# An attention tower in fp32: input loaded once and turned on TensorE, second weight half loaded once, weight loads on a second DMA queue

## Chip, cores and metric

The kernel runs on the 8 cores of one Trainium2 chip, with no traffic between them: each core computes two of the sixteen batch entries. The metric is the device time of one execution in microseconds, that of the slowest core.

## What is computed

The input x is 16 x 750 x 192 in fp32. It is padded to 768 tokens, cut into segments of 128 and thinned to every second token, so that each core has 2 batches of 384 tokens: 3 tiles of 128 tokens, each with two segments of 64.

```
scores = einsum(xs, xs) / sqrt(192)          # inside a segment of 64 tokens
h  = softmax(scores) @ xs
y  = layernorm(h)                            # eps 1e-5, no gain
q, k, v = y @ Wq.T + bq, y @ Wk.T + bk, y @ Wv.T + bv      # 12 heads of 16
q = softmax(q over the 16 of a head);  k = softmax(k over all tokens)
h2 = h + (q @ (k.T @ v) / sqrt(16)) @ Wp.T + bp
out = h2 + tree(layernorm(h2))               # a binary tree of 21 nodes: sign picks the way, gelu weighs it
```

## The kernel before

The kernel is written as one instruction list for each engine, with semaphores between them; nothing is scheduled by a compiler. The order of an engine's work is the order of the calls at the end of its block: SyncE (L237), GpSimd (L260, calls from L318), ScalarE (L334, calls from L423), VectorE (L484, calls from L655), TensorE (L769, calls from L950). The two batches are 0 and 1, the tiles t are 0 to 2. The work of both batches is interleaved by hand.

**Loads.** SyncE issues eleven loads in a row (L240 to L250). x comes in two layouts: by channel, `x_ch`, 96 partitions with both halves of the 192 channels (288 KB a batch, in three pieces), and by token, `x_tok`, 128 partitions (288 KB a batch) with a column of ones behind the 192. The projection weights come as three pieces of 304 KB: channels 0 to 127 (`w_raw` 0), channels 128 to 191 twice over (`w_raw` 1), and once more with the bias rows (`rest_raw`). The small `w_in` is loaded by GpSimd (L262).

**First stage, per batch.** TensorE forms the scores of a segment from `x_ch` (L780), VectorE takes the maxima of the whole batch (L516) and subtracts them (L520), ScalarE takes the exponential of the batch (L339), TensorE transposes it (L788), ScalarE copies it into block form `seg_pt` (`blocks`, L345), and TensorE multiplies it with `x_tok` (`segment_values`, L816), the ones giving the sums. VectorE inverts them (L525), ScalarE scales into `h` (`tokens`, L366), and then come the statistics (L530 to L538), the reciprocal root on GpSimd (L311) and `y` on VectorE (L542).

**Projections.** y is transposed on TensorE (tile by tile in batch 0, L822 and L823; in one chunk in batch 1, L831), and split into a rounded high part (ScalarE, `round_first` L373, `round_second` L378, and a copy of the second, `repeat_second` L385) and the rest (VectorE, L552 and L557). The weights are split the same way: high by ScalarE (L350, and L356 for the copy with the bias), low by VectorE (L499) and GpSimd (L285). Five passes of these parts make q, v and the router (`queries_and_values`, L875, 416 columns) and the keys (`keys`, L857, 384 columns).

**After that** keys are exponentiated and transposed (L389, L882), multiplied with the values (L892), masked by head (L593), projected (L900), queries normalised and transposed (L232, L910), and `attention` (L922) adds the result to h. The tree and the store end the kernel. Before that, `project_router` (L805) folds the router into the output weights; it needs `wp_nat`.

**Fillers.** `keep_warm` (L947) issues matmuls of 512 columns whose result nobody reads; 18 of them stand ahead of the first projection.

```
round_weights: act.wait_ge((w_a_loaded, w_b_loaded)[c], 16)
round_rest:    act.wait_ge(rest_loaded, 16)
```

## Time and profile before

| what | value |
|---|---|
| three runs, us | 50.19, 50.93, 51.47 (median 50.93) |
| profiled execution, us | 49.79 |
| its span, slowest core, us | 48.2 (cores: 47.6 to 48.2) |
| busy share TensorE / VectorE / ScalarE / GpSimd | 84% / 68% / 49% / 28% |
| read from HBM by a core | 2.53 MB |

The profiled execution took 49.79 us, its slowest core 48.2 us from first to last instruction; the 1.59 us between lie outside of the instructions. Times in the timeline count from the start of the span. A busy duration includes an engine's latency, so two instructions in a row can overlap: the distance of their starts says what one of them costs in a row of them.

### The profile page before, as it was taken

The page shows a single profiled execution, that of the slowest core. Times are in us where ns is not written, and L with a number is a line of the kernel's source. Part 1 is how long each engine was busy: PE and PEld are TensorE (multiplying, and loading weights), DVE is VectorE, ACT ScalarE, POOL GpSimd, SP SyncE. Part 2 cuts the span into 40 slices and gives each one's busy share as a digit, 9 for nine tenths or more (in the row PEclk, how much of TensorE's full clock was granted, in tenths as well). Part 3 has the DMA queues.
Part 4 walks back from the last instruction along what each step waited for, and adds up shares of the span by engine and source line. Part 5 has one row for each costly group of instructions (what it writes and reads, how often), then busy time and mean ns, then how long its engine had stood idle before and what let it go on. Part 6 is the DMA issues. An engine that isn't in the chain of part 4 may idle for free.

```text
span 48.2 us, 1147 instructions; the slowest of 8 cores (47.6 to 48.2 us)
## 1 busy us (share of the span) xinstructions
PE 40.4 (84%) x266; PEld 29.4 (61%) x266; DVE 32.8 (68%) x134; ACT 23.7 (49%) x67; POOL 13.5 (28%) x36
## 2 busy tenths in 40 slices
PE   0889969916969969999999999999997999879700
PEld 0314615607456737889999999999995964326200
DVE  0784182036993799999999868278949899838610
ACT  1900030096985597008989897999052014183100
POOL 1673000000978004620001600000701787750000
PEclk9999999999999999999999999999999999999955
DMA  0189499999300000000000000000000000000183
GB/s 0 43 181 186 147 270 295 316 307 254 92 9 7 0 14 7 0 0 0 0 0 0 0 0 0 0 0 14 0 0 7 0 0 0 7 0 0 67 309 113
DMA packets 2502, 3.19 MB, mean 66 GB/s; under 512 B 240, under 2 KB 1792, under 8 KB 2496
## 3 DMA queue, kind: packets, MB, share of 16 engines
q1 hardware_dynamic: 2464, 3.10, 23.5%
q0 software_dynamic: 32, 0.02, 0.5%
q8 instruction: 2, 0.03, 0.3%
q14 instruction: 4, 0.03, 0.2%
HBM read 2.53 MB, written 0.59 MB: 65 GB/s over the span
## 4 chain that ended last, share of the span: by engine, by line
PE 47%; DMA 16%; issue 9%; SPq 9%; DVE 8%; ACT 3%; DVEq 0%; ACTq 0%
DMA wp_nat<-wp_nat_dram 16%; PE psum L875 13%; PE psum L857 7%; PE psum L922 5%; PE psum L892 4%; PE psum L900 3%; PE psum L941 2%; PE psum L882 2%; PE psum L910 2%; PE psum L947 2%; PE psum L805 2%; PE psum L831 2%; PE psum L931 2%; SPq L247 2%; SPq L245 1%
## 5 line engine op out<-in xcount | busy, mean ns | idle before, releaser
L947 PE MATMUL psum<-warm 128*128 128x512 bf16 x32 | 9.7, 424 | 1.4 <-DVE warm L486 1.4
L875 PE MATMUL psum<-w_hi,yt 128*128 128x416 f32 x18 | 5.7, 369 | 0.5 <-DVE yt L557 0.5
L922 PE MATMUL psum<-mix,q_ch 97*128 97x224 f32 (+1 forms) x24 | 5.2, 356 | 0.3 <-DVE mix L599 0.3
L232 POOL TENSOR_TENSOR q_norm<-q_exp,q_rsum 128x288 f32<-128x288 f32 x2 | 1.9, 958 | 12.0 <-DVE q_rsum L580 12.0
L947 PEld LDWEIGHTS psum<-warm 128*128 128x128 bf16 x32 | 2.9, 103 | 3.8 <-issue 1.9
L922 PEld LDWEIGHTS psum<-mix,q_ch 97*128 97x128 f32 (+1 forms) x24 | 4.3, 189 | 0.6 <-issue 0.6
L311 POOL TENSOR_TENSOR rstd<-var,minus_half 128x1 f32<-128x1 f32 x6 | 3.2, 544 | 4.0 <-DVE var L538 4.0
L875 PE MATMUL psum<-w_lo,yt 128*128 128x416 f32 x12 | 4.2, 353 | 0.0
L875 PEld LDWEIGHTS psum<-w_hi,yt 128*128 128x128 f32 x18 | 3.4, 188 | 1.2 <-issue 1.2
L285 POOL TENSOR_TENSOR w_lo<-rest_raw,rest_hi 128x608 fp32r<-128x608 f32 x1 | 1.5, 1472 | 7.9 <-ACT rest_hi L356 7.9
L816 PE MATMUL psum<-x_tok,seg_pt 128*128 128x193 f32 x12 | 2.5, 333 | 1.3 <-ACT seg_pt L345 1.3
L857 PE MATMUL psum<-yt,w_hi 128*96 128x384 f32 x12 | 3.5, 344 | 0.0
L780 PEld LDWEIGHTS psum<-x_ch 96*64 96x64 f32 x48 | 2.0, 150 | 2.3 <-issue 2.3
L411 ACT ACTIVATE gelu<-h,rstd 128x32 f32<-128x32 f32 x6 | 1.7, 314 | 3.2 <-POOL rstd L316 3.1
L816 PEld LDWEIGHTS psum<-x_tok,seg_pt 128*128 128x128 f32 x12 | 2.0, 190 | 2.0 <-issue 1.8
L366 ACT ACTIVATE h<-psum,seg_rz 128x192 f32<-128x192 f32 x6 | 2.4, 417 | 1.4 <-DVE seg_rz L525 1.4
L339 ACT ACTIVATE seg_p<-seg_p 128x192 f32<-128x192 f32 x2 | 0.7, 358 | 4.5 <-DVE seg_p L520 4.5
L857 PE MATMUL psum<-yt,w_lo 128*96 128x384 f32 x8 | 2.7, 338 | 0.0
L499 DVE TENSOR_TENSOR w_lo<-w_raw,w_hi 128x608 fp32r<-128x608 f32 x1 | 0.8, 791 | 2.8 <-ACT w_hi L350 2.8
L373 ACT ACTIVATE yt<-psum 128x128 fp32r<-128x128 f32 (+1 forms) x4 | 1.3, 326 | 2.8 <-PE psum L831 2.8
L406 ACT ACTIVATE q_ch<-psum 96x384 f32<-96x384 f32 x4 | 1.8, 479 | 1.7 <-PE psum L910 1.7
L350 ACT ACTIVATE w_hi<-w_raw 128x608 fp32r<-128x608 f32 x2 | 1.4, 710 | 2.4 <-DMA w_raw<-w_qkv_dram 2.4
(101 smaller groups left out, 97.1 us busy)
## 6 DMA issues: line engine op xcount, KB each, us to landing
w_raw<-w_qkv_dram SPq DMA_DIRECT2D x2, 304.0 KB, 7.0
x_tok<-x_tok_dram SPq DMA_DIRECT2D x2, 288.0 KB, 6.9
rest_raw<-w_rest_dram SPq DMA_DIRECT2D x1, 304.0 KB, 7.2
x_ch<-x_ch_dram SPq DMA_DIRECT2D x1, 288.0 KB, 4.9
out<-result SPq DMA_DIRECT2D x1, 288.0 KB, 2.2
x_ch<-x_ch_dram SPq DMA_DIRECT2D x1, 192.0 KB, 3.2
out<-result SPq DMA_DIRECT2D x1, 192.0 KB, 2.0
wp_ext<-wp_t_dram SPq DMA_DIRECT2D x1, 168.0 KB, 7.3
```

Of the source, the lines that this page charges most:

```text
L232: return vec.tensor_tensor(by_head(q_norm[b][:, :, half_heads]), by_head(q_exp[b][:, :, half_heads]), q_rsum[b][:, :, g * GH:(g + 1) * GH] ...
L311: nc.gpsimd.tensor_tensor(rstd1[b][:, t:t + 1], var1[b][:, t:t + 1], minus_half[:, t:t + 1], ALU.pow).then_inc(rstd1_done, 1)
L366: nc.scalar.activation(h[b][:, t, :], bank(H_BANKS[b][t])[:, 0:D], ACT.Copy, scale=seg_rz[b][:, t:t + 1]).then_inc(h_copied, 1)
L406: nc.scalar.activation(q_ch[b][0:CH, g, :], q_ch_ps(b, g), ACT.Copy).then_inc(q_ch_copied, 1)
L411: nc.scalar.activation(gelu[b][:, t, :], h2[b][:, t, D:XD], ACT.Gelu, scale=rstd2[b][:, t:t + 1]).then_inc(gelu_done, 1)
L780: last = nc.tensor.matmul(s_ps(b)[half(s), t, :], segment, segment, start=(c == 0), stop=(c == 1))
L816: nc.tensor.matmul(bank(H_BANKS[b][t])[:, 0:D + 1], seg_pt[b][:, t, :], x_tok[b][:, t, :], start=True, stop=True).then_inc(h_done, 1)
L857: last = nc.tensor.matmul(k_ps(b, g), w[:, a, at:at + CH], yt[b][:, c, :], start=(i == 0), stop=(i == len(passes) - 1))
L875: last = nc.tensor.matmul(qv_ps(b, t), yt[b][:, c, t * P:(t + 1) * P], w[:, a, 0:QVR], start=(i == 0), stop=(i == len(passes) - 1))
L892: last = nc.tensor.matmul(kv_ps(b)[:, g, :], vr_tok[b][:, t, heads], k_tok[b][:, t, heads], start=(t == 0), stop=(t == NT - 1))
L922: last = nc.tensor.matmul(bank(OUT_BANKS[b][t])[:, 0:XD], q_ch[b][0:k, g, t * P:(t + 1) * P], mix[b][0:k, g, :], start=(g == 0), stop=(g = ...
L947: nc.tensor.matmul(bank(free_bank)[:, 0:wide * P].rearrange("p (r c) -> p r c", c=P), still, still.unsqueeze(1).to_broadcast([P, wide, P]) ...
```

## The change

- `x_ch` is no longer loaded. SyncE loads `x_tok` of both batches first, then `w_in` and the three later weights. TensorE transposes x (`turn_input`: 6 transposes a batch), and ScalarE or VectorE copies it to `x_ch` (`input_by_channel`: three copies of 96 x 256 in batch 0; one of 256 and one of 512 in batch 1).
- Channels 128 to 191 of the weights are loaded once, with two bias rows (`w_b`, 80 rows, 190 KB); `w_a` is as before. ScalarE issues both at its start, ahead of its table load. The copy in the upper partitions is made by GpSimd, the split with the bias by VectorE (`keep_bias`).
- Scores, maxima, exponentials, transposes and blocks of batch 0 go tile by tile. The maximum is no longer subtracted by VectorE: it is scaled and given to the exponential as its bias, and ScalarE sums the exponentials (`accum_out`). The column of ones goes.
- Statistics and y are taken from the unscaled sums in PSUM, with eps scaled by the square of the sum; `h` is written later. The deviation that the router needs is multiplied by the reciprocal sum.
- Ahead of the first projection stand 12 fillers instead of 18.
- The orders of all engines change; scores of batch 1, the router and `segment_values` of batch 1 move behind work of batch 0.

```diff
-            sp.dma_start(x_ch[0][:, 0, :, :], x_ch_in[0, :, 0]).then_inc(x_ch_first_loaded, 16)
-            sp.dma_start(x_ch[0][:, 1:NT, :, :], x_ch_in[0, :, 1:NT]).then_inc(x_ch_loaded[0], 16)
-            sp.dma_start(x_ch[1][:, :, :, :], x_ch_in[1]).then_inc(x_ch_loaded[1], 16)
-            sp.dma_start(x_tok[0][:, :, 0:D], x_tok_in[0]).then_inc(x_tok_loaded[0], 16)
-            sp.dma_start(w_raw[:, 0, :], w_qkv_in[:, 0, :]).then_inc(w_a_loaded, 16)
-            sp.dma_start(rest_raw[:, :], w_rest_in).then_inc(rest_loaded, 16)
-            sp.dma_start(w_raw[:, 1, :], w_qkv_in[:, 1, :]).then_inc(w_b_loaded, 16)
-            sp.dma_start(x_tok[1][:, :, 0:D], x_tok_in[1]).then_inc(x_tok_loaded[1], 16)
+            sp.dma_start(x_tok[0][:, :, :], x_tok_in[0]).then_inc(x_tok_loaded[0], 16)
+            sp.dma_start(x_tok[1][:, :, :], x_tok_in[1]).then_inc(x_tok_loaded[1], 16)
+            sp.dma_start(w_in[:, :], w_in_leaf).then_inc(w_in_loaded, 16)
...
+            def repeat_second_weights():
+                pool.wait_ge(w_b_loaded, 16)
+                nc.gpsimd.tensor_copy(w_hi[B0:P, 1, :], w_b_raw[0:B0, :]).then_inc(w_high_repeated, 1)
+                pool.wait_ge(w_high_repeated, 1)
...
+                pool.wait_ge(bias_kept, 1)
+                nc.gpsimd.tensor_tensor(w_lo[0:B0 + BIAS_ROWS, 1, :], w_b_raw[:, :], w_b_hi[:, :].bitcast(F32), ALU.subtract).then_inc(w_low_b_done, 1)
...
-            def exponentials(b):
-                act.wait_ge(s_shifted, b + 1)
-                nc.scalar.activation(seg_p[b][:, :, :], seg_p[b][:, :, :], ACT.Exp, scale=SCALE).then_inc(seg_exp_done, 1)
-            def blocks(b):
+            def input_by_channel(b, part):
+                act.wait_ge(x_turned, parts_turned_before(b, part) + 1)
+                tiles = TURN_PARTS[b][part]
+                nc.scalar.activation(x_ch[b][:, tiles, :, :], x_ps(b, tiles), ACT.Copy).then_inc(x_ch_by_scalar, 1)
+            def exponentials(b, t):
+                act.wait_ge(s_bias_done, score_parts_before(b, 0 if b else t) + 1)
+                nc.scalar.activation(seg_p[b][:, t, :], s_ps(b, slice(t, t + 1))[:, 0, :], ACT.Exp,
+                                     bias=s_bias[b][:, t:t + 1], scale=SCALE,
+                                     accum_out=seg_z[b][:, t:t + 1]).then_inc(seg_exp_done, 1)
+            def blocks(b, part):
+                tiles = SCORE_PARTS[b][part]
                 act.wait_ge(seg_pt_cleared, b + 1)
-                act.wait_ge(seg_pt_done, b + 1)
+                act.wait_ge(seg_pt_done, score_parts_before(b, part) + 1)
                 for s in range(2):
-                    nc.scalar.activation(seg_pt[b][half(s), :, half(s)], seg_pt_ps(b)[:, :, half(s)], ACT.Copy).then_inc(seg_pt_copied, 1)
-            def round_weights(c):
-                act.wait_ge((w_a_loaded, w_b_loaded)[c], 16)
-                nc.scalar.activation(w_hi[:, c, :], w_raw[:, c, :], ACT.Copy).then_inc(w_high_done, 1)
-            def round_rest():
-                act.wait_ge(rest_loaded, 16)
-                act.wait_ge(rows_marked, 2)
-                nc.scalar.activation(rest_hi[:, :], rest_raw[:, :], ACT.Copy, scale=rounded_rows[:, 0:1]).then_inc(rest_high_done, 1)
+                    nc.scalar.activation(seg_pt[b][half(s), tiles, half(s)], seg_pt_ps(b, tiles)[:, :, half(s)], ACT.Copy).then_inc(seg_pt_copied, 1)
+            def round_first_weights():
+                act.wait_ge(w_a_loaded, 16)
+                nc.scalar.activation(w_hi[:, 0, :], w_a_raw[:, :], ACT.Copy).then_inc(w_high_a_done, 1)
+            def round_second_weights():
+                act.wait_ge(w_b_loaded, 16)
+                nc.scalar.activation(w_hi[0:B0, 1, :], w_b_raw[0:B0, :], ACT.Copy).then_inc(w_high_b_done, 1)
...
+                act.wait_ge(seg_rz_done, b + 1)
+                act.wait_ge(y_done, NT * b + t + 1)
...
+            act.dma_start(w_b_raw[:, :], w_b_in).then_inc(w_b_loaded, 16)
+            act.dma_start(w_a_raw[:, :], w_a_in).then_inc(w_a_loaded, 16)
             nc.scalar.preload_act_table(ACT.Exp)
-            exponentials(0)
...
+                dve.wait_ge(w_b_loaded, 16)
+                dve.wait_ge(rows_marked, 2)
+                nc.vector.tensor_scalar(w_b_hi[:, :], w_b_raw[:, :], rounded_rows[:, 0:1], None, ALU.mult).then_inc(bias_kept, 1)
...
-            def score_maxima(b):
-                dve.wait_ge(s_done, b + 1)
-                nc.vector.tensor_reduce(s_max[b][:, :], s_ps(b), AX.X, ALU.max).then_inc(s_max_done, 1)
-            def shift_scores(b):
-                dve.wait_ge(s_max_done, b + 1)
-                nc.vector.tensor_tensor(seg_p[b][:, :, :], s_ps(b), s_max[b][:, :].unsqueeze(2).to_broadcast([P, NT, SEGTOK]),
-                                        ALU.subtract).then_inc(s_shifted, 1)
-            def segment_sums(b, t):
+            def score_maxima(b, part):
+                tiles = SCORE_PARTS[b][part]
+                dve.wait_ge(s_done, score_parts_before(b, part) + 1)
+                nc.vector.tensor_reduce(s_neg[b][:, tiles], s_ps(b, tiles), AX.X, ALU.max, negate=True).then_inc(s_neg_done, 1)
+            def scale_maxima(b, part):
+                tiles = SCORE_PARTS[b][part]
+                dve.wait_ge(s_neg_done, score_parts_before(b, part) + 1)
+                nc.vector.tensor_scalar(s_bias[b][:, tiles], s_neg[b][:, tiles], SCALE, None, ALU.mult).then_inc(s_bias_done, 1)
+            def input_by_channel(b, part):
+                dve.wait_ge(x_turned, parts_turned_before(b, part) + 1)
+                tiles = TURN_PARTS[b][part]
+                nc.vector.tensor_copy(x_ch[b][:, tiles, :, :], x_ps(b, tiles)).then_inc(x_ch_by_vector, 1)
+            def segment_sums(b):
+                dve.wait_ge(seg_exp_done, NT * (b + 1))
+                nc.vector.reciprocal(seg_rz[b][:, :], seg_z[b][:, :]).then_inc(seg_rz_done, 1)
+            def first_statistics(b, t):
                 dve.wait_ge(h_done, NT * b + t + 1)
-                nc.vector.reciprocal(seg_rz[b][:, t:t + 1], bank(H_BANKS[b][t])[:, D:D + 1]).then_inc(seg_rz_done, 1)
-            def first_statistics(b, t):
-                dve.wait_ge(h_copied, NT * b + t + 1)
-                nc.vector.bn_stats(stats1[b][:, t, :], h[b][:, t, :]).then_inc(stats1_done, 1)
+                nc.vector.bn_stats(stats1[b][:, t, :], bank(H_BANKS[b][t])[:, 0:D]).then_inc(stats1_done, 1)
+            def scale_epsilon(b):
+                dve.wait_ge(seg_exp_done, NT * (b + 1))
+                nc.vector.scalar_tensor_tensor(seg_eps[b][:, :], seg_z[b][:, :], EPS, seg_z[b][:, :], ALU.mult, ALU.mult).then_inc(seg_eps_done, 1)
...
-                nc.vector.tensor_scalar(y[b][:, t, 0:D], h[b][:, t, :], moments1[b][:, t, 0:1], rstd1[b][:, t:t + 1],
+                nc.vector.tensor_scalar(y[b][:, t, 0:D], bank(H_BANKS[b][t])[:, 0:D], moments1[b][:, t, 0:1], rstd1[b][:, t:t + 1],
...
+            def turn_input(b, part):
+                if part == 0:
+                    pe.wait_ge(ident_built, 1)
+                    pe.wait_ge(x_tok_loaded[b], 16)
+                if b == 1 and part == 0:
+                    pe.wait_ge(seg_exp_done, 2)
+                tiles = TURN_PARTS[b][part]
+                for t in range(tiles.start, tiles.stop):
+                    for c in range(2):
+                        last = nc.tensor.transpose(x_ps(b, tiles)[:, t - tiles.start, c, :], x_tok[b][:, t, c * CH:(c + 1) * CH], ident[:, :])
+                last.then_inc(x_turned, 1)
...
+                if b == 0:
+                    pe.wait_ge(*((x_ch_by_vector, 1), (x_ch_by_scalar, 1), (x_ch_by_vector, 2))[t])
+                elif t == 0:
+                    pe.wait_ge(x_ch_by_scalar, 3)
...
+                if b == 0 or t == NT - 1:
...
+                if b == 0:
+                    pe.wait_ge(seg_pt_copied, 2 * (t + 1))
+                elif t == 0:
+                    pe.wait_ge(seg_pt_copied, 2 * (NT + 1))
...
-            keep_warm(ROUTER_BANK, 4)
+            keep_warm(FILLER_BANK, 5)
+            turn_input(0, 0)
+            turn_input(0, 1)
+            turn_input(0, 2)
             scores(0, 0)
-            keep_warm(ROUTER_BANK, 2)
```

ScalarE from its start, before. `seg_p` are the exponentials, `seg_pt` the blocks.

```order
L423 ACT_TABLE_LOAD
L339 ACTIVATE seg_p<-seg_p 128x192
L350 ACTIVATE w_hi<-w_raw 128x608
L345 ACTIVATE seg_pt<-psum 64x3x64 x2
L356 ACTIVATE rest_hi<-rest_raw,rounded_rows 128x608
L366 ACTIVATE h<-psum,seg_rz 128x192
L339 ACTIVATE seg_p<-seg_p 128x192
L366 ACTIVATE h<-psum,seg_rz 128x192 x2
L345 ACTIVATE seg_pt<-psum 64x3x64 x2
L350 ACTIVATE w_hi<-w_raw 128x608
```

ScalarE from its start after the change; the first `x_ch` is a copy of batch 0, the last two are of batch 1.

```order
L461 DMA w_b_raw<-w_b_dram 80x608
L462 DMA w_a_raw<-w_a_dram 128x608
L463 ACT_TABLE_LOAD
L369 ACTIVATE x_ch<-psum 96x256
L374 ACTIVATE seg_p,seg_z<-psum,s_bias 128x64 x2
L383 ACTIVATE seg_pt<-psum 64x64 x2
L374 ACTIVATE seg_p,seg_z<-psum,s_bias 128x64
L383 ACTIVATE seg_pt<-psum 64x64 x4
L393 ACTIVATE w_hi<-w_b_raw 64x608
L388 ACTIVATE w_hi<-w_a_raw 128x608
L369 ACTIVATE x_ch<-psum 96x256
L369 ACTIVATE x_ch<-psum 96x512
```

The two weight loads and six blocks of one tile stand where three instructions of a batch stood; the rounding of both weight halves (L393, L388) has moved behind all exponentials and blocks of batch 0.

TensorE from its first instruction, before. `warm` are the fillers, L780 the scores (L871 after), L788 the transposed exponentials, L816 `segment_values` (L910 after).

```order
L947 MATMUL psum<-warm 128x512 x4
L780 MATMUL psum<-x_ch 64x64 x4
L947 MATMUL psum<-warm 128x512 x2
L780 MATMUL psum<-x_ch 64x64 x8
L947 MATMUL psum<-warm 128x512 x4
L788 MATMUL psum<-ident,seg_p 64x128 x3
L947 MATMUL psum<-warm 128x512 x2
L780 MATMUL psum<-x_ch 64x64 x12
L795 MATMUL psum<-ident,w_in_c 96x32 x2
L947 MATMUL psum<-warm 128x512 x2
L816 MATMUL psum<-x_tok,seg_pt 128x193 x3
```

TensorE from its first instruction after the change; L859 are the transposes of x, L880 those of the exponentials.

```order
L1062 MATMUL psum<-warm 128x512 x5
L859 MATMUL psum<-ident,x_tok 96x128 x6
L871 MATMUL psum<-x_ch 64x64 x12
L1062 MATMUL psum<-warm 128x512 x2
L880 MATMUL psum<-ident,seg_p 64x128 x2
L1062 MATMUL psum<-warm 128x512
L910 MATMUL psum<-x_tok,seg_pt 128x192
L880 MATMUL psum<-ident,seg_p 64x128
L910 MATMUL psum<-x_tok,seg_pt 128x192 x2
L1062 MATMUL psum<-warm 128x512
L859 MATMUL psum<-ident,x_tok 96x128 x6
L1062 MATMUL psum<-warm 128x512 x2
```

The six transposes of x (L859) stand ahead of the scores, and the scores of batch 1 are no longer ahead of `segment_values` of batch 0.

TensorE from the first projection of batch 0 (four rows L875, five passes) to the next, before.

```order
L875 MATMUL psum<-w_hi,yt 128x416
L875 MATMUL psum<-w_lo,yt 128x416
L875 MATMUL psum<-w_hi,yt 128x416 x2
L875 MATMUL psum<-w_lo,yt 128x416
L875 MATMUL psum<-w_hi,yt 128x416
L875 MATMUL psum<-w_lo,yt 128x416
L875 MATMUL psum<-w_hi,yt 128x416 x2
L875 MATMUL psum<-w_lo,yt 128x416
L875 MATMUL psum<-w_hi,yt 128x416
```

The same after the change.

```order
L990 MATMUL psum<-w_hi,yt 128x416
L990 MATMUL psum<-w_lo,yt 128x416
L990 MATMUL psum<-w_hi,yt 128x416 x2
L990 MATMUL psum<-w_lo,yt 128x416
L916 MATMUL psum<-ident,y 128x128
L917 MATMUL psum<-ident,y 64x128
L880 MATMUL psum<-ident,seg_p 64x128 x3
L888 MATMUL psum<-ident,w_in_c 96x32 x2
L898 MATMUL psum<-router,wp_nat 97x32 x2
L898 MATMUL psum<-router,wp_nat 96x32 x2
L910 MATMUL psum<-x_tok,seg_pt 128x192 x3
L990 MATMUL psum<-w_hi,yt 128x416
```

Between the first and the second projection stand now the third tile's transposes (L916, L917), and of batch 1 the transposed exponentials (L880), the router (L888, L898) and `segment_values` (L910).

## Rows read from the trace of the kernel before

**Rows 1.** Chain of waits of core 1: start us, us, what

```profile
5.73 7.86 DMA wp_nat<-wp_nat_dram
```

**Rows 2.** ScalarE timeline: where it waits for weights, and its pace

```profile
9.61 0.71 ACT L350 ACTIVATE w_hi<-w_raw 128x608 fp32r<-128x608 f32 x1 [2.42 <-DMA w_raw<-w_qkv_dram]
...
11.12 0.80 ACT L356 ACTIVATE rest_hi<-rest_raw,rounded_rows 128x608 fp32r<-128x608 f32 x1 [0.25 <-DMA rest_raw<-w_rest_dram]
...
16.57 0.27 ACT L373 ACTIVATE yt<-psum 128x128 fp32r<-128x128 f32 x1
16.73 0.26 ACT L378 ACTIVATE yt<-psum 64x128 fp32r<-64x128 f32 x1
16.89 0.41 ACT L366 ACTIVATE h<-psum,seg_rz 128x192 f32<-128x192 f32 x1
...
24.35 0.58 ACT L389 ACTIVATE k_exp<-psum,k_neg 96x384 f32<-96x384 f32 x1 [0.21 <-DVE k_neg L561]
24.83 0.19 ACT L389 ACTIVATION_READ_ACCUMULATOR k_exp<-psum,k_neg 96x1 f32 x1
```

**Rows 3.** Windows, core 1: stretch, length, then busy us of PE, PEld, DVE, ACT, POOL

```profile
17.90:22.00 4.10, 4.10 (x22) 3.37 (x23) 3.98 (x19) 1.22 (x6) 1.62 (x3) 1.00 0.01 2
22.00:26.00 4.00, 4.00 (x24) 3.74 (x23) 3.94 (x11) 3.64 (x10) 0.00 (x0) 1.00 0.00 0
30.00:35.50 5.50, 5.50 (x45) 5.13 (x44) 3.86 (x11) 3.99 (x8) 0.96 (x1) 1.00 0.01 3
```

**Rows 4.** TensorE timeline: start us, us, instructions; marks of both batches

```profile
12.98 0.49 PE L788 MATMUL psum<-ident,seg_p 128*64 128x128 f32 x3
...
13.86 0.84 PE L805 MATMUL psum<-router,wp_nat 96*97 96x32 f32 x8 [0.39 <-DMA wp_nat<-wp_nat_dram]
...
16.27 0.49 PE L816 MATMUL psum<-x_tok,seg_pt 128*128 128x193 f32 x2
...
17.86 0.43 PE L875 MATMUL psum<-w_hi,yt 128*128 128x416 f32 x1 [0.47 <-DVE yt L557]
...
19.05 0.43 PE L875 MATMUL psum<-w_hi,yt 128*128 128x416 f32 x1
...
24.54 0.35 PE L875 MATMUL psum<-w_hi,yt 128*128 128x416 f32 x1
```

**Rows 5.** DMA issues: KB each, us from issue to landing

```profile
out<-result SPq DMA_DIRECT2D x1, 288.0 KB, 2.2
x_ch<-x_ch_dram SPq DMA_DIRECT2D x1, 192.0 KB, 3.2
```

**Rows 6.** SyncE queue, timeline: issues of the first two input pieces

```profile
1.05 0.39 SPq L240 DMA_DIRECT2D x_ch<-x_ch_dram  x1
...
1.50 0.41 SPq L241 DMA_DIRECT2D x_ch<-x_ch_dram  x1
```

**Rows 7.** Windows 2 to 5 us, all cores: most and least traffic (last column, GB/s)

```profile
2.00:5.00 3.00, 3.00 (x16) 0.99 (x15) 1.89 (x5) 0.34 (x1) 1.74 (x11) 1.00 0.88 213
...
2.00:5.00 3.00, 2.90 (x15) 0.86 (x13) 1.89 (x5) 0.34 (x1) 1.75 (x11) 1.00 0.78 130
```

**Rows 8.** VectorE timeline: first statistics and first normalised tile of batch 0

```profile
12.68 0.36 DVE L530 BATCH_NORM_STATS2 stats<-h 128x6 f32<-128x192 f32 x1
...
14.83 0.41 DVE L542 TENSOR_SCALAR y<-h,moments,rstd 128x192 f32<-128x192 f32 x1 [0.36 <-issue]
```

**Rows 9.** TensorE timeline of core 1, filler matmuls

```profile
3.46 0.70 PE L780 MATMUL psum<-x_ch 96*64 96x64 f32 x8 [0.20 <-DMA x_ch<-x_ch_dram]
...
5.73 1.04 PE L947 MATMUL psum<-warm 128*128 128x512 bf16 x4
```

**Rows 10.** GpSimd timeline: the first reciprocal roots

```profile
13.81 1.68 POOL L311 TENSOR_TENSOR rstd<-var,minus_half 128x1 f32<-128x1 f32 x3 [0.27 <-DVE var L538]
```

**Rows 11.** The same of core 0, and its transposes

```profile
5.94 1.89 PE L947 MATMUL psum<-warm 128*128 128x512 bf16 x4
7.62 0.85 PE L788 MATMUL psum<-ident,seg_p 128*64 128x128 f32 x3
```

428 lines of the change are left out of this document (240 added, 188 removed).

## The prediction

> **What bounds the kernel now.** I read the chain of waits first, then the windows, then the timelines of single engines, since the chain of the slowest core begins with a transfer and ends in TensorE. The reader is to see in the chain that until 13.6 us core 1 waits for `wp_nat`, which stands ninth in SyncE's queue and takes 7.86 us from issue to landing [rows 1]. In ScalarE's timeline: it waits 2.42 us for the first weights, which it rounds at 9.61, and again for the second piece until 11.12, and the blocks and `h` of batch 0 stand behind these [rows 2]. So the first 13 us are bound by the order in which loads land. In the windows the picture turns: from 17.9 to 35.5 us TensorE is busy for the whole of each stretch, and VectorE for 3.98 of 4.10 and 3.94 of 4.00 us in the first two [rows 3]. From there, a microsecond is gained only if work in front of TensorE goes, or if TensorE starts on that row of work sooner. The marks that I compare are the starts of the first projection at 17.86, of the second at 19.05, and 24.54, where the third projection, the transposed chunk of batch 1 and three of the four key groups are done [rows 4].
>
> **The first transfer.** The scores of batch 0 now need all of `x_tok` 0, 288 KB. In the kernel before, the first 288 KB of x (96 and 192 KB) had landed 3.2 us after the second piece's issue at 1.50, so at 4.7 us [rows 5, 6]. A bound below: a store of 288 KB alone took 2.2 us [rows 5], and with the first issue at 1.05 that is 3.3. A bound above: `w_b` (190 KB) is issued at the same moment by ScalarE. If both share the engines evenly, 480 KB have to move; from 2 to 5 us a core moved between 213 and 130 GB/s [rows 7], so that takes 2.3 to 3.8 us from 2.0: landing at 4.3 to 5.8. I take 4.7, the measured landing of as many bytes with another piece of x right behind.
> The Trainium skill speaks against the second queue: DMA: Bandwidth & Descriptors, section "Issuing engines are not separate DMA queues", says that DMAs of several engines run on the same 16 DMA engines and interleave, so that a second issuer saves only issue time. No run here shows two such queues; by that rule the sum would go by the shared figure, 4.3 to 5.8, and not by 3.3.
> The gap in ScalarE, two issues ahead of its table load (about 0.4 us each, like SyncE's [rows 6]), is covered by the same transfer, since nothing for ScalarE is there before it.
>
> **First stage of batch 0, from 4.7.** Three transposes take 0.49 us [rows 4]; two take 0.38, to 5.15 with the gaps. A copy of 256 columns from PSUM lies between an activation of 384 (0.58) and one of 128 columns (0.27) [rows 2]: 0.41, to 5.65. The scores of a tile took 0.70 us for 8 passes at the lower of TensorE's levels [rows 9]; I take 0.5: 6.2. This whole part is new, as `x_ch` came ready before. VectorE copies tile 2 and then takes the maxima of tiles 0 and 1 before the first scaling, so the first exponential starts at 7.1. An exponential with its sum is an activation and a read: 0.58 and 0.19 for 384 columns [rows 2]; for 64 columns I estimate 0.42 for both. Three of them and six blocks of about 0.17 keep ScalarE until 9.5, with one wait for a transpose; the products of the three tiles are done at 8.85, 9.55 and 9.9. Statistics take 0.36 us [rows 8], moments and variance together not more: 0.7 us for a tile, but those of tile 1 stand between, so the first variance is there at 10.1. From the first reciprocal root's start to its y it took 13.81 to 14.83, 1.02 us [rows 8, 10]: y at 11.2, done 11.6. The other bound for that step is the root's mean alone, a third of 1.68, so 0.56 us [rows 10].
> The weights have landed by then: half a megabyte less x and one piece of weights less are ahead of them; both are rounded by 10.7, GpSimd and VectorE have their parts hidden behind this stage. If that cover went, the first projection would start late by as much as the last of them.
>
> **To the first projection.** ScalarE now has the weights' rounding (0.71 each, less the 0.1 by which two activations overlap: at 16.57 one of 0.27 us is followed 0.16 later [rows 2]) and the copies of batch 1's x, until 11.6; TensorE puts the scores of batch 1 (24 passes, some 1.0 us) between tiles 0 and 1 of y: 12.3 to 13.3. The first projection starts at 13.55, against 17.86: 4.3 us sooner.
>
> **What gives it back.** Behind that projection (0.93 us by the marks at 17.86 and 19.05, less its waits) TensorE has work that stood ahead of it before: the third tile of y 0.35; the transposed exponentials of batch 1, 0.49; the router's two small transposes, by the same row not over 0.33, taken as 0.28, and its projection 0.84; three products at 0.34 [rows 4]. That is 3.0 us. And it isn't dense: the exponentials of batch 1 are queued on ScalarE behind the rounding of tile 1 (rounds at 0.16 each, `tokens` 0.32 [rows 2]) and end at 15.25, so the transposes run from 15.35 to 15.85, and the router, a copy on VectorE and its projection follow in a row to 17.25. The products end at 18.2. The second projection starts there, against 19.05: 0.85 us sooner. Of 4.3 us, 3.45 are passed back.
> From 19.05 to 24.54 TensorE's work is the same in both, 5.5 us. The change has `keys` of batch 0 ahead of the transposed chunk, which covers the wait for the last y of batch 1, and a wait of about 0.15 for the low part of batch 1. So 0.7 us remain. Behind it TensorE is full to 35.5 [rows 3], with the same instructions in a slightly other order, and the lead goes through. The passes with 80 rows instead of 128 stream as many columns, so I cost them at nothing; `std` times the reciprocal sum, two small VectorE operations, are hidden behind `attention`; the bounds of both are 0 and 0.2 us. The lead of 0.7 us makes the profiled execution's span of 48.2 us 47.5, and with the 1.59 us around it 49.1 us for 49.79. The median of the runs, 50.93, is 1.1 us above that execution; I lay the same 0.7 us on it: 50.2 us.
>
> **Rivals.**
> A. *The first stage runs ahead further.* x lands at 3.8, between the bound of the store alone and my figure (0.9 sooner), and the root costs 0.56 and not 1.02. That is 1.36 us more at the first projection; all that follows up to the second hangs on the chain through y and ScalarE, so it goes through: 48.8 us. For it: the loads are fewer (2.53 MB fall by 1.1 MB), and `wp_nat`, which ends the first part of the chain [rows 1], is early. Against it: traffic in the first microseconds was at most 213 GB/s on any core [rows 7].
> B. *TensorE stays at its lower level, and the kernel is slower.* The four fillers at 5.7 took 1.04 us on core 1 and 1.89 on core 0 (2.4 and 1.2 GHz by the time of 512 columns), three transposes 0.49 and 0.85, while the granted clock reads 1.00 [rows 4, 7, 9, 11]. Before, TensorE was nearly always busy until 7 us; now five fillers end at about 3.7, it waits a microsecond for x, and much of what follows are small transposes and passes with waits between. If it stays low from 3.7 to the end of batch 1's products, the path grows by 0.1 to 0.4 us each for the turned x, scores, transposes and products, 0.9 up to y; 0.5 for the scores of batch 1; 0.8 for the first projection; 1.2 for router and products, of which ScalarE covers 0.6. Sum 2.8, less the lead of 0.7: 2.1 us slower, 53.0. It decides against the change once more than 0.7 us of this is paid, so when the level is low past about 10 us; I take a return to the upper level in the first projection's stretch, 1.9 us: 52.1 us.
> The Trainium skill has a rule that makes this likelier: TensorE: Matmul & The Clock Gate, "Part 4: PE-mode transpose", says that transposes don't count as busy for the gate in the way that matmuls do. No row here tells the two apart; by it the twelve added transposes would not help to raise the clock, and B's 52.1 would be the result.
> C. *All is passed back.* Low level only up to `h` of batch 0 (0.7), or x at 5.4 (0.7): 50.9 us. Full windows from 17.9 on [rows 3] speak for it, since then only the order decides.
>
> **How the numbers follow.** My forecast, 50.2, has a chance of 0.38; A 0.28; B 0.21; C 0.13. A change within 2% (1.0 us) is about what a measurement of this kernel can't tell from none. Faster by more: A, and a quarter of my own case (x at 4.3 gives 49.8): 0.38. Slower: B, 0.21, and 0.01 of the rest. Within: 0.40. The range reaches from a little below A to B: 48.5 to 52.2 us; the forecast's own is 49.5 to 50.9.
>
> **What would show it.** Right: the first projection starts near 13.6 and the second near 18.2, with a wait for the exponentials of batch 1 between them; the scores start near 5.6; TensorE is full from the second projection to 35. Wrong: scores past 6.5 (the first transfer); fillers behind the first scores at above 0.4 us each, or passes of 416 columns at 0.35 us distance (the clock); the second projection before 17 (A), or gaps between keys and `attention` that weren't there (then the new orders cost, and not the first stage).

## The result, and the profile after

| | kernel before | changed kernel |
|---|---|---|
| median of 4 runs each, us | 51.2 (50.19 to 51.96) | 54.83 (54.37 to 54.94) |
| profiled execution, us | 49.79 | 54.94 |
| spans of the cores, us | 47.6 to 48.2 | 51.2 to 53.4 |

The ratio is 1.082, 95% interval 1.059 to 1.106: slower, where the prediction had 50.2 us and a range up to 52.2. Ratios and their intervals compare only executions in which no die of the chip ran slowed, so that a ratio can differ a little from the quotient of the medians, and a version with too few such executions has no interval.

The page of the changed kernel, core 4: TensorE is busy for 82% of a longer span (84% before), and the row of its granted clock has two slices at 0.5 and one at 0.7, from 21.4 to 25.4 us.

```profile
span 53.4 us, 1231 instructions; the slowest of 8 cores (51.2 to 53.4 us)
PE 43.9 (82%) x270; PEld 32.7 (61%) x270; DVE 36.1 (68%) x139; ACT 26.3 (49%) x83; POOL 13.6 (25%) x36
PEclk9999999999999999557999999999999999999995
```

Two kinds of cores have to be kept apart. On cores 2, 5 and 7 the clock stays up; on the other five it falls once to the lower level between 18 and 26 us. I read the fast kind on core 5 and the slow kind on core 4. TensorE's timeline of core 5 (start us, us, what; the marks of [rows 4] are L990 for L875, L910 for L816, L880 for L788, L898 for L805):

```profile
4.89 1.49 PE L859 MATMUL psum<-ident,x_tok 128*96 128x128 f32 x6 [1.20 <-DMA x_tok<-x_tok_dram]
6.31 1.60 PE L871 MATMUL psum<-x_ch 96*64 96x64 f32 x24
7.84 1.01 PE L1062 MATMUL psum<-warm 128*128 128x512 bf16 x2
8.67 0.55 PE L880 MATMUL psum<-ident,seg_p 128*64 128x128 f32 x2
...
9.65 0.56 PE L910 MATMUL psum<-x_tok,seg_pt 128*128 128x192 f32 x2 [0.23 <-ACT seg_pt L383]
...
15.38 0.43 PE L990 MATMUL psum<-w_hi,yt 128*128 128x416 f32 x1
...
17.57 0.49 PE L880 MATMUL psum<-ident,seg_p 128*64 128x128 f32 x3 [0.58 <-ACT seg_p L374]
17.99 0.28 PE L888 MATMUL psum<-ident,w_in_c 32*96 32x32 f32 x2
18.74 0.84 PE L898 MATMUL psum<-router,wp_nat 96*97 96x32 f32 x8 [0.47 <-DVE router L565]
19.41 1.22 PE L910 MATMUL psum<-x_tok,seg_pt 128*128 128x192 f32 x6
20.34 0.49 PE L990 MATMUL psum<-w_hi,yt 128*128 128x416 f32 x1
...
23.75 0.88 PE L927 MATMUL psum<-ident,y 128*128 128x128 f32 x6 [0.33 <-DVE y L607]
```

The first projection is 2.5 us sooner than on core 1 before, not 4.3; between it and the second stands what the prediction said would stand there, with two waits, in front of the transposes of batch 1's exponentials and in front of the router. Its last line is new: TensorE waits for `y` of batch 1, which it never did in [rows 3]. The windows from the second projection to the product of keys and values, on core 5 (length, then busy us of PE, PEld, DVE, ACT, POOL), show it as 0.5 us of holes in a stretch that was without any before:

```profile
20.34:31.20 10.86, 10.34 (x62) 9.28 (x61) 9.55 (x31) 7.88 (x24) 2.23 (x4) 1.00 0.00 0
```

ScalarE of core 5 shows the exponentials one by one, the third behind the blocks of the first tile, and those of batch 1 only after the rounding of a tile of batch 0:

```profile
7.97 0.32 ACT L374 ACTIVATE seg_p<-psum,s_bias 128x64 f32<-128x64 f32 x1 [1.54 <-DVE s_bias L575]
...
9.05 0.46 ACT L383 ACTIVATE seg_pt<-psum 64x64 f32<-64x64 f32 x2 [0.26 <-PE psum L880]
9.54 0.32 ACT L374 ACTIVATE seg_p<-psum,s_bias 128x64 f32<-128x64 f32 x1
...
16.43 0.32 ACT L374 ACTIVATE seg_p<-psum,s_bias 128x64 f32<-128x64 f32 x1 [0.30 <-issue]
```

VectorE and GpSimd of core 5 where the statistics of batch 0 begin ([rows 8, 10] before); `seg_eps` is `scale_epsilon`:

```profile
10.15 0.54 DVE L594 SCALAR_TENSOR_TENSOR seg_eps<-seg_z 128x3 f32<-128x3 f32 x1
10.61 0.35 DVE L589 BATCH_NORM_STATS2 stats<-psum 128x6 f32<-128x192 f32 x1
...
13.08 0.48 DVE L607 TENSOR_SCALAR y<-psum,moments,rstd 128x192 f32<-128x192 f32 x1 [0.36 <-POOL rstd L337]
```

```profile
9.21 1.47 POOL L311 TENSOR_TENSOR w_lo<-w_b_raw,w_b_hi 80x608 fp32r<-80x608 f32 x1 [3.82 <-DVE w_b_hi L547]
...
11.73 1.67 POOL L337 TENSOR_TENSOR rstd<-var,minus_half 128x1 f32<-128x1 f32 x3 [1.06 <-DVE var L603]
```

Last the clock: windows of 20 to 22 us of core 3, then of core 5 (PE busy, clock), and the first projections behind the segment values on core 4, where passes of 416 columns come 0.35 us apart (0.19 on core 5):

```profile
20.00:22.00 2.00, 2.00 (x8) 0.50 0.00 0
20.00:22.00 2.00, 2.00 (x13) 1.00 0.00 0
```

```profile
23.11 0.55 PE L990 MATMUL psum<-w_lo,yt 80*128 80x416 f32 x1
23.45 0.55 PE L990 MATMUL psum<-w_hi,yt 128*128 128x416 f32 x1
23.80 0.55 PE L990 MATMUL psum<-w_lo,yt 128*128 128x416 f32 x1
```

Laid beside the forecast, by stretch (us; the marks are the starts of the first and second projection and of keys times values):

| stretch | before, core 1 | forecast | after, core 5 | after, core 4 |
|---|---|---|---|---|
| start to first projection | 17.86 | 13.55 | 15.38 | 16.41 |
| first to second | 1.19 | 4.65 | 4.96 | 5.06 |
| second to keys times values | 9.74 | 9.9 | 10.86 | 11.79 |
| from there to the end | 19.4 | 19.4 | 20.0 | 20.1 |
| span | 48.2 | 47.5 | 51.2 | 53.4 |

Four questions follow: what holds the first stage back, what the clock costs, what makes the middle longer, and whether some part of the change is worth having alone.

### The profile page after: what moved, and what is told of

It is laid out like the page before. It is cut to its first block, busy times and chain, and to the rows that moved or that the text cites. A ratio compares the mean times of both kernels' runs of the same rounds, so it can differ in the third digit from the quotient of the medians.

```text
span 53.4 us, 1231 instructions; the slowest of 8 cores (51.2 to 53.4 us)
## 1 busy us (share of the span) xinstructions
PE 43.9 (82%) x270; PEld 32.7 (61%) x270; DVE 36.1 (68%) x139; ACT 26.3 (49%) x83; POOL 13.6 (25%) x36
## 3 DMA queue, kind: packets, MB, share of 16 engines
q1 hardware_dynamic: 1232, 1.60, 10.1%
HBM read 1.51 MB, written 0.59 MB: 39 GB/s over the span
## 4 chain that ended last, share of the span: by engine, by line
PE 63%; issue 10%; DVE 9%; DMA 8%; ACT 3%; DVEq 1%; ACTq 0%
PE psum L990 11%; DMA x_tok<-x_tok_dram 8%; PE psum L1037 7%; PE psum L958 6%; PE psum L910 5%; PE psum L871 5%; PE psum L1007 4%; PE psum L1056 3%; PE psum L1062 3%; PE psum L1015 3%; PE psum L1025 3%; PE psum L859 3%; PE psum L880 2%; PE psum L1046 2%; PE psum L997 2%
## 5 line engine op out<-in xcount | busy, mean ns | idle before, releaser
L1062 PE MATMUL psum<-warm 128*128 128x512 bf16 x24 | 8.2, 461 | 1.4 <-DVE warm L534 1.4
L990 PE MATMUL psum<-w_hi,yt 128*128 128x416 f32 x18 | 6.9, 441 | 0.0
L990 PE MATMUL psum<-w_lo,yt 128*128 128x416 f32 (+1 forms) x12 | 4.9, 406 | 0.0
L990 PEld LDWEIGHTS psum<-w_hi,yt 128*128 128x128 f32 x18 | 4.3, 237 | 0.2
L859 PE MATMUL psum<-ident,x_tok 128*96 128x128 f32 x12 | 2.3, 347 | 1.8 <-DMA x_tok<-x_tok_dram 1.8
L910 PE MATMUL psum<-x_tok,seg_pt 128*128 128x192 f32 x12 | 3.4, 403 | 0.3 <-ACT seg_pt L383 0.3
L859 PEld LDWEIGHTS psum<-ident,x_tok 128*96 128x96 f32 x12 | 1.7, 160 | 2.9 <-issue 2.7
L626 DVE TENSOR_REDUCE k_neg<-psum 96x1 f32<-96x384 f32 x4 | 2.2, 551 | 1.6 <-PE psum L958 1.5
L404 ACT ACTIVATE h<-psum,seg_rz 128x192 f32<-128x192 f32 x6 | 2.4, 416 | 1.4 <-DVE y L607 1.4
L369 ACT ACTIVATE x_ch<-psum 96x256 f32<-96x256 f32 (+1 forms) x3 | 1.4, 450 | 3.5 <-PE psum L859 3.4
L607 DVE TENSOR_SCALAR y<-psum,moments,rstd 128x192 f32<-128x192 f32 x6 | 2.8, 474 | 0.4 <-POOL rstd L337 0.4
L910 PEld LDWEIGHTS psum<-x_tok,seg_pt 128*128 128x128 f32 x12 | 2.1, 214 | 1.4 <-issue 1.3
L990 PEld LDWEIGHTS psum<-w_lo,yt 128*128 128x128 f32 (+1 forms) x12 | 2.8, 233 | 0.1
```

What stands on the lines that cost most here:

```text
L404: nc.scalar.activation(h[b][:, t, :], bank(H_BANKS[b][t])[:, 0:D], ACT.Copy, scale=seg_rz[b][:, t:t + 1]).then_inc(h_copied, 1)
L607: nc.vector.tensor_scalar(y[b][:, t, 0:D], bank(H_BANKS[b][t])[:, 0:D], moments1[b][:, t, 0:1], rstd1[b][:, t:t + 1], ALU.subtract, ALU.mu ...
L626: nc.vector.tensor_reduce(k_neg[b][:, g:g + 1], k_ps(b, g), AX.X, ALU.max, negate=True).then_inc(k_neg_done, 1)
L859: last = nc.tensor.transpose(x_ps(b, tiles)[:, t - tiles.start, c, :], x_tok[b][:, t, c * CH:(c + 1) * CH], ident[:, :])
L910: nc.tensor.matmul(bank(H_BANKS[b][t])[:, 0:D], seg_pt[b][:, t, :], x_tok[b][:, t, :], start=True, stop=True).then_inc(h_done, 1)
L990: last = nc.tensor.matmul(qv_ps(b, t), yt[b][0:rows, c, t * P:(t + 1) * P], w[0:rows, a, 0:QVR], start=(i == 0), stop=(i == len(passes) - 1))
```

## The experiments

x lands at another moment on each core and in each execution. So stretches that begin with the transposes of x are compared core by core, and times by their medians; "clock 1.00" means every stretch of 2 us from 4 to 40 us, on every core.

**The clock.** Seven fillers behind the first projection:

```diff
             transpose_tile(2)
+            keep_warm(0, 3)
             transpose_exponentials(1, 0)
             transpose_router()
+            keep_warm(0, 3)
             project_router()
+            keep_warm(0, 1)
```

> The changed kernel with seven more filler matmuls where TensorE waits between its first and second projection (three after the third tile is transposed, three before the router is projected, one before batch 1's segment values); nothing else. Clock theory: the granted clock falls on five of eight cores at 19 to 25 us because TensorE waits a good part of the stretch before; with the waits filled it stays at 1.00 on all cores, the slow cores' second projection takes 2.0 us as on core 5 and not 3.5, and the kernel takes 52.5 to 53.3 us instead of 54.8. Rival, the fall has nothing to do with the waits: the clocks of the stretch stay at 0.5 to 0.8 on about as many cores and the time stays within 0.5 us of 54.8.

54.93 us, ratio 1.089 (1.068 to 1.109). The clock is 1.00; the window of 20 to 22 us of core 3 now reads

```profile
20.00:22.00 2.00, 2.00 (x18) 1.00 0.00 0
```

From the transposes of x to keys times values it takes 26.6 to 26.9 us on every core; in the changed kernel it was 26.3 where the clock stays up and 27.5 to 27.8 where it falls. A part of that difference, 0.1 to 0.4 us, is there already at the first projection, before the fall; from the first projection to keys times values it is 16.9 for 15.8 us. So the fall costs a core 1.0 to 1.1 us, and the fillers, which take 0.3 themselves, give back the rest. Yet the time is the same: in the profiled execution x was turned as late as 6.62 us on core 3, and this core alone set the span of 53.9. That the clock is not the whole loss is shown; what it is worth in the metric stays open.

Ten fillers instead of five ahead of the transposes of x:

```diff
-            keep_warm(FILLER_BANK, 5)
+            keep_warm(FILLER_BANK, 10)
             turn_input(0, 0)
```

> The changed kernel with ten fillers instead of five ahead of the first turning of x. First-stage theory: turning and scores run at the lower level because TensorE waits about 1.2 us for x; with fillers up to the landing the six turns take 0.8 us instead of 1.5 and the 24 score passes 1.0 instead of 1.6, so the first exponential and the first projection come 0.7 to 1.0 us sooner; the time falls by 0.3 to 0.8 us if that lead lasts, and by nothing if the order behind it (rival) hands it back. If the level was low for another reason, turns and scores keep 1.5 and 1.6 us.

54.32 us (53.81 to 54.56), without an interval. The 24 passes of the scores take 0.94 us on core 5 instead of 1.60,

```profile
6.89 0.94 PE L871 MATMUL psum<-x_ch 96*64 96x64 f32 x24 [0.24 <-DVE x_ch L581]
```

and the first projection comes 9.5 to 9.7 us after the transposes of x instead of 10.5 to 10.9. So the lower level in the first stage costs a core 1.0 us. The median is 0.5 us below that of the changed kernel, but the ranges overlap (54.37 to 54.94 there), so that what it is worth in the time is not shown. On three cores the fillers held x up as well: it had landed at 5.2 to 5.4 us, and the transposes began at 5.62. The later fall is still there, on four cores.

The reverse, in the kernel before: it loses eight of the fillers ahead of its first projection. There are twenty of them, and not the 18 named above.

```diff
-            keep_warm(H_BANKS[0][0], 2)
             segment_values(0, 0)
...
-            keep_warm(COEF_BANKS[0], 2)
             transpose_exponentials(1)
             project_router()
-            keep_warm(COEF_BANKS[0], 4)
```

> The kernel before without eight of its twenty filler matmuls ahead of the first projection (two ahead of segment_values(0, 0), two and four around transpose_exponentials(1) and project_router); nothing else. Clock theory: with TensorE waiting there the granted clock falls on most cores between 13 and 24 us, passes of 416 columns then stand 0.35 us apart and not 0.19, and the kernel loses 1 to 2.5 us. Rival: fillers do not matter to the clock at this place; clock 1.00, time within 0.3 us of the kernel before.

50.9 us, ratio 1.011 (0.998 to 1.024): not told from no change. In the profiled execution the clock fell on five cores between 10 and 22 us. Windows from 14 to 16 us of core 5, with the fall, and of core 4, without (PE busy, clock):

```profile
14.00:16.00 2.00, 1.22 (x8) 0.50 0.03 9
```

```profile
14.00:16.00 2.00, 2.00 (x18) 1.00 0.02 4
```

Cores with the fall start the first projection at 18.2 to 19.8 and have spans of 48.6 to 50.4, the others start at 17.0 to 17.1 and have 47.3 to 47.6. So the fall lasts longer there than in the changed kernel, and costs a core more: 1.0 to 3.1 us of span. It comes on some cores and not on others, and those without it are no slower than in the kernel before with all its fillers.

**The second projection, or batch 1's first stage.** Here the second projection stands ahead of batch 1's exponentials and the router:

```diff
             transpose_tile(2)
+            queries_and_values(0, 1)
             transpose_exponentials(1, 0)
...
             segment_values(1, 2)
-            queries_and_values(0, 1)
```

> The changed kernel with tile 1's products and what they need put ahead of batch 1's first stage on three engines: on TensorE queries_and_values(0, 1) right behind transpose_tile(2), on ScalarE repeat_second(0, 1) ahead of exponentials(1, 0), on VectorE the two low halves of tile 1 ahead of center_router and copy_router. Order theory: the second projection was ready but queued behind the router and batch 1's segment values; it starts at about 17.5 us instead of 20.3 (core 5), TensorE has about 1 us less waiting before 22 us, and the kernel gains 0.7 to 1.5 us, more (2 to 3) if the fuller stretch also keeps the clock at 1.00. Rival, batch 1's first stage is what limits from there: the second projection starts sooner, batch 1's segment values go from 19.4 to about 20.2 us, and keys_by_values(0) still starts at 31.2 us on core 5, with the time within 0.3 us.

55.11 us, 1.090 (1.073 to 1.107). The second projection starts at 17.2 to 18.2 us, three microseconds sooner, the clock is 1.00, and the stretch from the transposes of x to keys times values is 26.6 to 27.0 us, as long as ever. The time gained is waited for later (core 5):

```profile
23.81 0.34 PE L958 MATMUL psum<-yt,w_lo 80*96 80x384 f32 x1
25.44 0.43 PE L927 MATMUL psum<-ident,y 128*128 128x128 f32 x2 [1.29 <-DVE y L607]
```

So the second projection, at which the prediction closed its sum, does not set the end. `y` of batch 1 does: its exponentials, blocks, `segment_values`, statistics and root. Where the clock stays up (cores 2, 5 and 7 of the changed kernel, every core of e1 and of this run), TensorE starts on the transposes of batch 1's `y` 0.1 us after the last `y` ends, and 7.5 us later on keys times values, wherever the second projection stands. Where the clock falls, TensorE comes to these transposes 0.3 to 1.2 us after the last `y`: there it is TensorE itself that is late.

If so, batch 1's exponentials ahead of the first rounding should help. They were put there, with its blocks behind the first `tokens`, and VectorE's order followed:

```diff
+            exponentials(1, 0)
+            exponentials(1, 1)
+            exponentials(1, 2)
             round_first(0, 0)
             round_second(0, 0)
+            repeat_second(0, 0)
             tokens(0, 0)
+            blocks(1, 0)
```

> The changed kernel with batch 1's first stage issued sooner on three engines: turn_input(1, ...) right behind the second transposed exponentials of batch 0 and scores(1, ...) ahead of transpose_tile(0) on TensorE, its copies by channel ahead of the weight rounding and its exponentials ahead of round_first(0, 0) on ScalarE, its statistics ahead of the router's work on VectorE; tile 1's products behind transpose_tile(2). The transfers and batch 0's chain are left as they are. Order theory: what sets the second half is batch 1's first stage, not tile 1's products; its segment values come at about 16 to 17 us instead of 19.4 (core 5 of the changed kernel, x at 4.9) and the time from the first turning to keys_by_values(0) falls from 26.3 us by 1 to 2 us, the kernel to 53 us. Rival, the weights or VectorE's queue set it: 26.3 stays within 0.3 us, and so does the time.

62.7 us, without an interval: by far the worst. The first projection starts at 17.7 to 19.0 us, since the scores of batch 1 and its exponentials now stand ahead of `yt`, and TensorE waits for `h` of batch 1 (core 0, L404 is `tokens`):

```profile
29.81 1.51 PE L927 MATMUL psum<-ident,y 128*128 128x128 f32 x6 [2.71 <-ACT h L404]
```

The clock is low as well, on four cores from about 25 to 34 us; but cores 5 and 7, where it is low only between 28 and 32, still have spans of 57.1 and 57.0. The hand-made order tied both batches together. The last `y` of batch 1 was there 2.7 to 4.4 us before TensorE took it, so that something else was the bound here: the run shows how dear an order can be, and says nothing for or against the chain.

A third order moves pieces on four engines: batch 1's exponentials between the tiles of batch 0, their transposes ahead of the first projection, the router's projection behind the second. It also has eight of the twelve fillers ahead of x, where the changed kernel has five. Of TensorE:

```diff
             transpose_tile(2)
             transpose_exponentials(1, 0)
+            queries_and_values(0, 0)
             transpose_router()
-            project_router()
             segment_values(1, 0)
...
             queries_and_values(0, 1)
+            project_router()
```

> The changed kernel with its two queues and the same instructions, in another order on all four engines: batch 1's scores and turning stand between batch 0's segment values, its segment values directly behind queries_and_values(0, 0) and ahead of the router's projection, statistics, exponentials and rounding in the order in which their inputs come, by the durations of the traces so far. Order theory: the change lost by its order more than by its transfers; from the first turning to keys_by_values(0) it takes about 24 us instead of 26.3 to 27.7, batch 1's last y comes 2 to 3 us sooner, and the kernel takes 51.5 to 52.5 us instead of 54.8. Rival, the arrival of x and the low clock set it whatever the order: 54 us or more.

53.11 us, 1.056 (1.046 to 1.065): 1.7 us less than the changed kernel by the medians, 1.3 by the ratios. From the transposes of x to keys times values it takes 24.2 to 24.6 us on the four cores where x was turned before 5.4 us, and 25.5 to 25.9 on the other four (5.7 to 6.7). The windows of core 6, from its first projection to the second and on to keys times values (PE busy second, then PEld, DVE, ACT, POOL), answer to 4.96 us with 3.91 busy and 10.86 with 10.34 of the changed kernel's core 5:

```profile
15.81:18.14 2.33, 2.33 (x15) 1.95 (x14) 1.58 (x7) 1.71 (x7) 0.00 (x0) 1.00 0.03 7
18.14:29.29 11.15, 10.95 (x71) 9.94 (x71) 9.83 (x34) 7.80 (x24) 2.28 (x4) 1.00 0.00 0
```

The holes of the middle were a matter of order, and are nearly gone. But not all of the 2.1 us between 26.3 and 24.2 is order: core 6 also ran its transposes and scores at TensorE's upper level. Beside e2, which has them at that level in the old order and takes 25.3 us, the new order is worth 1.1. From keys times values to the end it takes 19.4 us on seven cores and 19.6 on one, as in the kernel before.

Spans still reach from 48.7 (core 6) to 51.9 us (core 4). Half of that is x, which was turned 1.6 us later on core 4; the other half is TensorE's level. The fillers end at 4.9 to 5.0 us on every core. Where x was turned within 0.4 us of that, the level was back up by the end of the scores; on cores 1, 4 and 7 TensorE had waited 0.7 to 1.7 us, and the 24 passes ran at half pace (core 6, then core 1). On core 2 the granted clock was low between 8 and 16 us.

```profile
6.40 0.94 PE L871 MATMUL psum<-x_ch 96*64 96x64 f32 x24 [0.47 <-DVE x_ch L581]
```

```profile
7.12 1.60 PE L871 MATMUL psum<-x_ch 96*64 96x64 f32 x24
```

The end of the kernel, in an order nearer to the one before:

```diff
             gelus(0, 2)
+            coefficients(0, 0)
             gelus(1, 0)
             gelus(1, 1)
-            coefficients(0, 0)
```

> The changed kernel with the order of the kernel before from the first add_attention on (VectorE's statistics and leaf paths, ScalarE's coefficients(0, 0) ahead of gelus(1, 0), TensorE's leaves(0, 1) ahead of transpose_coefficients(1, 0)). Tail theory: the changed order costs 0.5 to 0.6 us between the first attention product and the first leaves (10.42 us against 9.84 to 9.88); with the old order that is 9.9 and the kernel gains 0.4 to 0.6 us. Rival: the tail is longer because batch 1's mix comes later, whatever the order; 10.4 stays.

55.37 us, 1.087 (1.076 to 1.099). From `attention` to the first output of the tree it is 9.6 us instead of 10.4, but the attention itself starts 0.4 later and the end takes 0.4 longer. From keys times values to the end it is 19.9 to 20.1 us instead of 20.0 to 20.4: this order gives back next to nothing of the 0.6 us that the tail had lost. The order of e9 gave back all of it, so the loss was one of order after all, and not one of the 80 rows or of the deviation, which e9 has too.

**The queue.** Both weight loads on SyncE's queue, between x of batch 0 and x of batch 1:

```diff
             sp.dma_start(x_tok[0][:, :, :], x_tok_in[0]).then_inc(x_tok_loaded[0], 16)
+            sp.dma_start(w_b_raw[:, :], w_b_in).then_inc(w_b_loaded, 16)
+            sp.dma_start(w_a_raw[:, :], w_a_in).then_inc(w_a_loaded, 16)
             sp.dma_start(x_tok[1][:, :, :], x_tok_in[1]).then_inc(x_tok_loaded[1], 16)
...
-            act.dma_start(w_b_raw[:, :], w_b_in).then_inc(w_b_loaded, 16)
-            act.dma_start(w_a_raw[:, :], w_a_in).then_inc(w_a_loaded, 16)
```

> The changed kernel with both weight loads issued by SP behind x_tok of batch 0 and ahead of that of batch 1, as on one queue; ScalarE issues none. Transfer theory: x_tok of batch 0 shares the engines with two weight loads; alone in front it lands 0.7 to 1.2 us sooner than 4.9 to 5.9 us, the first projection follows by as much, and the time falls by 0.3 to 1 us. Rival, the two queues cost x nothing (its landing is set by its own 295 KB and the other cores' loads): turns start within 0.2 us of before, and the weights land 1 to 2 us later without being waited for; the time stays within 0.3 us of 54.8.

53.72 us, 1.063 (1.050 to 1.077): 1.1 us less. x is turned at 4.16 to 5.07 us (median 4.71) for 4.89 to 5.87 (5.30). The DMA issues of core 5 (KB, median us from issue to landing), changed kernel and this one:

```profile
x_tok<-x_tok_dram SPq DMA_DIRECT2D x2, 288.0 KB, 5.3
w_a_raw<-w_a_dram ACTq DMA_DIRECT2D x1, 304.0 KB, 7.1
...
w_b_raw<-w_b_dram ACTq DMA_DIRECT2D x1, 190.0 KB, 3.5
```

```profile
x_tok<-x_tok_dram SPq DMA_DIRECT2D x2, 288.0 KB, 4.5
w_a_raw<-w_a_dram SPq DMA_DIRECT2D x1, 304.0 KB, 5.3
...
w_b_raw<-w_b_dram SPq DMA_DIRECT2D x1, 190.0 KB, 3.1
```

The queue of this run issues `w_b` at 1.51 and `w_a` at 1.97 us, against 1.06 and 1.50 on ScalarE's:

```profile
1.51 0.42 SPq L260 DMA_DIRECT2D w_b_raw<-w_b_dram  x1
1.97 0.42 SPq L261 DMA_DIRECT2D w_a_raw<-w_a_dram  x1
```

With 3.1 and 5.3 us to their landings they are there at 4.6 and 7.3 on core 5, against 4.6 and 8.6. By the medians of the cores `w_b` lands at 5.3 for 5.0 us and `w_a` at 7.4 for 8.8. The first piece of x no longer starts beside `w_b`, with `w_a` and another 288 KB of x 0.45 us behind, but alone, with `w_b` behind it and the other x last. Whether the second issuer cost the time or the order in which the loads start isn't told apart. The clock is 1.00 up to 40 us in this run, so that a part of the 1.1 us may be the clock's.

By the Trainium skill, DMA: Bandwidth & Descriptors, "Issuing engines are not separate DMA queues", DMAs of several issuers interleave on the same engines. The trace agrees: x landed 0.6 us later with two issuers.

One queue and a new order together, twice:

> The same on the kernel with one queue: both weight loads issued by SP behind x_tok of batch 0, the order worked out anew for its arrivals. If queue and order add up (the queue alone gave 1.1 us), 50.5 to 51.5 us, about the kernel before; if they overlap, 51.5 to 52.5.

> The changed kernel on one queue, in an order worked out anew that also keeps VectorE's operations that read only SBUF apart from GpSimd's long ones (in the run before, w_lo on VectorE took 2.05 us beside GpSimd's w_lo instead of 0.78), and with six more filler matmuls. If order, port and clock are what that run still lost, its two projections start at 14.7 to 15.3 and 17 us, the clock stays at 1.00 in the middle, and the kernel takes 50.8 to 51.8 us against 54.0 for that run. If the time stays over 53 us, something else of the changed loads costs it.

54.02 us, 1.077 (1.067 to 1.088), and 53.27 us, 1.060 (1.049 to 1.070): no sum of the two gains. x is turned at 4.2 to 5.1 us, but the first projection starts at 17.8 to 19.0 and 17.0 to 17.7, and the clock falls between 14 and 22 us on four and on three cores. In the first of them both low parts of the weights met, on VectorE and on GpSimd (core 5):

```profile
13.02 2.05 DVE L552 TENSOR_TENSOR w_lo<-w_a_raw,w_hi 128x608 fp32r<-128x608 f32 x1
```

```profile
12.95 1.47 POOL L313 TENSOR_TENSOR w_lo<-w_b_raw,w_b_hi 80x608 fp32r<-80x608 f32 x1
```

VectorE's took 0.78 us in the changed kernel, and 0.79 in the second of these versions, where GpSimd's comes later. Here it ends 0.65 us behind GpSimd's; y and the first projection wait behind it. The same pattern is in the changed kernel's `seg_eps`, three columns in 0.54 us that end as GpSimd's `w_lo` ends (9.21 and 1.47 make 10.68); on the other cores it took 0.40 to 0.70. To test it, `scale_epsilon` was moved behind the statistics:

```diff
-            scale_epsilon(0)
             first_statistics(0, 0)
             first_moments(0, 0)
             first_statistics(0, 1)
+            scale_epsilon(0)
```

> The changed kernel with one line moved on VectorE: scale_epsilon(0) behind first_statistics(0, 1), ahead of first_variances(0, 0), its first reader. In the changed kernel this operation on three numbers a partition took 0.54 us beside GpSimd's w_lo (9.21 to 10.68 us on core 5) and 0.16 us without it, with the statistics queued behind. Port theory (GpSimd's operation holds what VectorE needs to read SBUF): moved, it takes 0.16 us, batch 0's first statistics start 0.3 to 0.4 us sooner after the first segment value, the first projection too, and the kernel gains 0 to 0.3 us, which the middle may pass back. Rival: the 0.5 us are the operation's own and come along.

```profile
12.53 0.14 DVE L594 SCALAR_TENSOR_TENSOR seg_eps<-seg_z 128x3 f32<-128x3 f32 x1
```

0.14 us on core 5, so the mechanism holds: alone, the operation costs a quarter. The time is 55.58 us, 1.108 (1.096 to 1.120); x was turned at up to 6.55 us and the clock fell on four cores. By the medians of the cores the statistics began 0.2 us sooner behind the first product (0.8 for 1.0), but the first root 0.2 later (2.3 for 2.1), since the operation now stands between the second statistics and the first variance. So nothing was gained at the first projection, and whether the 0.4 us were on the path in the old place stays open.

By the Trainium skill, SBUF — State Buffer, "Who interferes with whom", a VectorE instruction with two inputs in SBUF contends with a GpSimd instruction that reads SBUF. The trace agrees: `w_lo` went from 0.78 to 2.05 us. `y`, which reads its tile from PSUM, took 0.48 us beside GpSimd's roots; the runs with a `y` that reads from SBUF, further down, show another case.

**Turning.** x loaded both ways again, the rest of the change kept:

```diff
+            sp.dma_start(x_ch[0][:, 0, :, :], x_ch_in[0, :, 0]).then_inc(x_ch_first_loaded, 16)
+            sp.dma_start(x_ch[0][:, 1:NT, :, :], x_ch_in[0, :, 1:NT]).then_inc(x_ch_loaded[0], 16)
             sp.dma_start(x_tok[0][:, :, :], x_tok_in[0]).then_inc(x_tok_loaded[0], 16)
+            sp.dma_start(x_ch[1][:, :, :, :], x_ch_in[1]).then_inc(x_ch_loaded[1], 16)
...
-            turn_input(0, 0)
-            turn_input(0, 1)
-            turn_input(0, 2)
```

> The changed kernel with x loaded both ways again, as before: tile 0 by channel, the other two by channel, then x by token, from SyncE's queue; no turning on TensorE and no copies by channel. The half loaded once, the tile-wise first stage and the weights on ScalarE's queue stay. If the turning is what costs (it delays scores and exponentials), scores start at about 3.3 us, the first exponential's matrix is there by 5, and what is left is the landing of x by token (7 to 8.5 us): first segment value 7.5 to 8.7 instead of 9.65 to 10.9, first projection 14.5 to 15.5, time 53.0 to 54.0. If instead the order of batch 1's first stage behind the first projection sets the end, the stretch from the first projection to the attention stays at about 20 us and the time stays within 0.5 us of 54.8. If the landing of x by token behind both loads by channel is later than 10 us, the first segment value is no sooner and the turning cost nothing.

55.02 us, 1.085 (1.071 to 1.099). Scores start at 4.2 to 5.0 us, later than the 3.3 expected, since the weights' queue slows this first piece too. Seven cores have spans of 50.0 to 51.4 us with the clock at 1.00, 1 to 2 less than most cores of the changed kernel; the first segment value is at 8.8 to 10.1 instead of 9.6 to 10.8. Core 5 alone has 53.2 and sets the time: there 24 passes of scores take 1.60 us again, and the first projection starts at 16.8 and not at 14.4 to 15.8.

```profile
14.94 1.60 PE L846 MATMUL psum<-x_ch 96*64 96x64 f32 x24
...
17.31 0.55 PE L968 MATMUL psum<-w_lo,yt 128*128 128x416 f32 x1
17.66 0.90 PE L968 MATMUL psum<-w_hi,yt 128*128 128x416 f32 x2
```

At 17.31 us passes of 416 columns still start 0.35 us apart there, though the windows give a granted clock of 1.00. So turning costs 0.6 us at the first segment value on the median core (9.6 for 10.1); that is a part of the loss, and not the larger, and in the time none of it is seen.

**Is a part worth having?** The kernel before with the second weight half loaded once, in three and in five rounds:

```diff
-            sp.dma_start(w_raw[:, 0, :], w_qkv_in[:, 0, :]).then_inc(w_a_loaded, 16)
-            sp.dma_start(rest_raw[:, :], w_rest_in).then_inc(rest_loaded, 16)
-            sp.dma_start(w_raw[:, 1, :], w_qkv_in[:, 1, :]).then_inc(w_b_loaded, 16)
+            sp.dma_start(w_a_raw[:, :], w_a_in).then_inc(w_a_loaded, 16)
+            sp.dma_start(w_b_raw[:, :], w_b_in).then_inc(w_b_loaded, 16)
```

> The kernel before with the second weight half loaded once alone (190 KB in place of 304 + 304 KB), on SP's queue at its old place; GpSimd repeats the 64 rows, ScalarE rounds the same. Bandwidth theory: w_a and x_tok of batch 0 were issued ahead of it and land when they did, so nothing on batch 0's path moves: wp_nat lands 0.5 to 1.5 us sooner and its 0.4 us wait goes, time within 0.4 us of the kernel before. Rival, fewer bytes in flight bring w_a in 0.5 us or more sooner and with it the blocks and the first projection: 50.3 us or less.

> The kernel before with the second weight half loaded once alone (as in the earlier run of the same kernel), in five rounds. One theory: w_hi's load, away from the queue, lets wp_nat land sooner, and the first stage with it: 0.5 to 1.5% faster (50.2 to 50.4 for 50.9). Its rival: the copy on VectorE that takes the load's place costs what the landing gives: within 0.3% of the kernel before.

50.61 us, 0.986 (0.979 to 0.993), then 51.15 us, 0.999 (0.988 to 1.010). The gain of the first is not borne out by the second: no change. 418 KB less to load (190 for two times 304) are worth nothing that can be told. The copy, which GpSimd makes and not VectorE as the second expectation says, costs nothing in the time either, though beside it VectorE's `w_lo` took 1.2 to 1.3 us instead of 0.79 on five cores of the first run.

The kernel before with the blocks and `tokens` of batch 0 ahead of the weights' rounding, and what hangs on it moved on the other engines (of ScalarE):

```diff
             exponentials(0)
-            round_weights(0)
             blocks(0)
-            round_rest()
             tokens(0, 0)
...
             tokens(0, 2)
+            round_weights(0)
+            exponentials(1)
+            round_rest()
```

> The kernel before, all transfers as they are, with one part of the change alone: ScalarE rounds no weight ahead of the segment blocks of batch 0 (blocks(0) and the three tokens(0, t) ahead of round_weights(0)), the low half of the weights goes behind the statistics on VectorE and GpSimd, segment_values(0, ...) ahead of scores(1, ...) on TensorE. Order theory: ScalarE's 2.4 us wait for the first weights sits ahead of the blocks; without it the segment values of batch 0 start when x_tok has landed, at 8.4 to 9 us instead of 11.2, and the first projection at 14.5 to 15.5 instead of 17.9, near the first projection of the changed kernel (15.4 to 16.5) with none of its new loads. If the lead is kept through the middle the kernel takes 48.5 to 49.5 us against 51.1; rival, the middle passes it back (batch 1's first stage is late): 50.5 to 51.3 us.

53.49 us (53.32 to 54.51), without an interval. The first segment value starts at 9.0 to 10.1 us instead of 10.6 to 11.4, and the first projection at 19.4 to 20.6 instead of 17.2 to 17.9. It isn't the weights that are late: on core 4 both low parts are done by 16.4 us, and the projection waits for a copy of `yt`, which ScalarE makes behind `h` of batch 1:

```profile
19.90 0.43 PE L875 MATMUL psum<-w_hi,yt 128*128 128x416 f32 x1 [1.03 <-ACT yt L385]
```

The clock falls on three cores, but even the other five have spans of 50.0 to 50.9 us. This is the change's own plan in small: stage one sooner, the rest not.

New orders for the kernel before, alone and with the half loaded once (twice):

> The kernel before, all transfers as they were, with a new order alone: 48.8 to 50 us. Beside the run with the second weight half loaded once it tells what the smaller load is worth under a new order (0 to 0.5 us), and beside the changed kernel in a new order what turning x on TensorE costs (expected 2 to 3 us, from x's later arrival by 1.5 to 2.4 us and the six turns).

> The kernel before with the second weight half loaded once (x still loaded twice, by channel and by token, no turning) and the order worked out anew in the same way. Order theory: the kernel before had an order to gain from as well (ScalarE's wait for the first weights ahead of the blocks of batch 0): first projection at 15.5 to 16.5 us, the kernel 48.3 to 49.5 us against 50.9, faster than both. Rival, its middle is full of TensorE work and passes the lead back: 50 to 51 us.

> The kernel before with the second weight half loaded once, an order worked out anew with the same regard to the port, and seven more filler matmuls (two ahead of the third tile's transposes, five ahead of the first projection), so that the clock does not fall at 18 to 24 us, as it did on four cores of the last such run (kv at 31 us there, 27.8 to 28.9 us on the others). If both held it back: middle of the kernel at full clock on all cores, 49.0 to 50.0 us, faster than the kernel before. Rival: landings of x_tok and the clock still spread over the cores, and the slowest one sets 50.5 us or more.

51.98 us, 1.022 (1.010 to 1.035); 53.54 us, 1.063 (1.050 to 1.076); 52.25 us, 1.039 (1.029 to 1.049). Each has cores at 47.5 to 48.3 us, as the kernel before, and others at 51.0, 51.9 and 50.8, where `x_tok` landed late (first segment value at 11.2 to 11.6) and, in the first two, the clock fell as well. And each has on all cores what was to be kept apart: one `y` of batch 0, which reads `h` from SBUF here, takes 1.4 to 1.6 us beside GpSimd's `w_lo` instead of 0.38. Core 0 of e11, VectorE and GpSimd:

```profile
14.41 1.53 DVE L550 TENSOR_SCALAR y<-h,moments,rstd 128x192 f32<-128x192 f32 x1
```

```profile
14.36 1.46 POOL L291 TENSOR_TENSOR w_lo<-w_b_raw,w_b_hi 80x608 fp32r<-80x608 f32 x1
```

What these orders would give without that pair isn't known. The metric is the slowest of eight cores, and an order that is good on one core and thin against a late load is not good. No version beat the kernel before.

## Why the prediction was wrong

- **The first transfer**: 4.7 us, bounds 3.3 and 5.8. Measured 4.89 to 5.87. The value taken was below every core; the right one was the mean of the shared bounds, 5.0 or more, and for the slowest core the upper one. With one queue it is 4.71 (e4): the step was mis-sized by what moves beside this load.
- **First stage of batch 0**: the step that failed first. On core 5, transposes and copies took 1.42 us for 0.95, scores and maxima to the first exponential 1.66 for 1.45, and from there to y 5.11 for 4.1. The first two ran at TensorE's lower level, for which rival B had the prices; the last is the chain of exponentials, blocks, products and statistics up to the first root (0.7) and from there to `y` (1.35 us for 1.02). Together the first projection came at 15.38 for 13.55, on core 4 at 16.41: 1.5 to 2.5 us of lead instead of 4.3.
- **What gives it back**: 4.65 us between the projections, measured 4.96. Work and order were right, and so was the wait for batch 1's exponentials, in front of which stands the third tile.
- **"The lead goes through"**: the second step that failed. The prediction closed its sum at the second projection, whose lead was to pass to the end. Behind it came 0.5 us of waits, for `y` of batch 1 above all, and longer work; the stretch took 10.86 us for 9.9. e3 shows that its end was not set by the second projection but by the last `y` of batch 1, and e9 beside e2 that another order of the same work saves 1.1 us from the transposes of x to keys times values.
- **The costs at 0 to 0.2** (80 rows, deviation, new order of the tail): 0.6 us longer on core 5 from keys times values to the end. The order of e6 gave next to nothing back, that of e9 all of it: the term that was too small is the new order of the tail.
- **Rival B**, the clock, had the sign and 0.21. Its place was wrong in half: the level was low in the first stage (1.0 us by e2), up again by 9 us on core 5, and fell once more at about 20 us on five cores (1.0 to 1.1 us). The first is part of the loss; but with the second gone (e1, e3) the kernel is as slow. **Rival C** had the mechanism nearest to what was seen, more handed back than gained, and stopped it at nothing lost. No rival had batch 1's first stage becoming the bound.
- **Rival A** found nothing for it: x came later, and three roots together took 1.67 us as before [rows 10], with 1.35 us from the start of the first to `y`.

Of the signs of being wrong that it named, three came: scores past 6.5 us on four cores, two fillers behind the first scores in 1.01 us and passes of 416 columns 0.35 us apart, and gaps between keys and `attention`.

By stretch, from the forecast's 47.5 to core 5's 51.2 us: 1.8 before the first projection, 0.3 up to the second, 1.0 up to keys times values, 0.6 behind. Core 4 adds 0.6 for the later x, 0.4 more up to the first projection, 0.9 in the stretch in which its clock is low, and 0.2 elsewhere: 53.4. What a fall of the clock is worth in the metric, where late x and a fall must meet on one core, stays open.

## What to carry to other kernels

When work is moved from ahead of a mark to behind it, follow the moved work's own chain to where its result is wanted, and close the sum there, not at the next mark of the engine that is full. A lead at the front is worth only what the last of these chains lets through. And where the metric is the slowest of eight cores, size a first load by its latest core, and put nothing beside it that isn't wanted as soon.

## What the runs showed of the hardware

- With the weights on a second issuer's queue, and the second 288 KB of x next on the first, the first 288 KB landed 0.6 us later on the median core than alone in front of one queue (5.2 for 4.6 us). The weights gained little by it: `w_b` landed at 5.0 for 5.3 us, `w_a` at 8.8 for 7.4.
- A VectorE operation on two operands in SBUF beside a long GpSimd operation ended only after that one: 2.05 us for 0.78, and 0.54 for 0.14 on three columns. So did `y` with its one tile in SBUF: 1.53 us for 0.38 beside the subtraction of 80 x 608 (e11). `y` beside GpSimd's roots was not stretched: 0.48 us from PSUM in the changed kernel, 0.41 from SBUF in the kernel before [rows 8, 10].
- The granted clock fell on some cores and not on others in the same execution, at the same work: five of eight in the changed kernel, none with seven fillers more, five in the kernel before with eight fillers less. Where passes ran at half pace early in the kernel (24 passes 1.60 us for 0.94), the granted clock in the windows read 1.00 all the same, and on core 5 of e17 it did so while passes of 416 columns stood 0.35 us apart at 17.3 us. So a low level is to be looked for in the distance of equal passes, too.
